# Graph layer on one core: the stores of the count matrix move from ScalarE's queue to SyncE's, with the loads reordered around them

### What does this kernel compute?

```python
h = relu(layernorm(x))
m = h[src] + edge_attr
aggr = segment_sum(m, dst, N)
x = x + (1 + eps) * h + relu(aggr @ W1 + b1) @ W2 + b2
h = relu(layernorm(x))
q, k, v = h[src] @ qW, h[dst] @ kW, h[dst] @ vW          # 4 heads of 24
w = exp(clip(sum(q * k), -10, 10))                       # one per edge and head
w = w / (segment_sum(w, src, N)[src] + 1e-8)
x = x + h + segment_sum(w * v, src, N)
```

### What was edited?

ScalarE no longer issues the stores of the counts. SyncE issues them, each after a wait for the copy, between its loads. The first half of the attributes and the targets of the next tile are loaded in the middle of the tile before it. The node rows and queries of a tile are stored in the tile in which they are made, instead of in the following one. No arithmetic changes.

```diff
@@ SyncE, edge loop
+                def firsts_of(b):
+                    return [sp.value_load(coarse_i[0:1, bass.ds(b * CPT + w, 1)], min_val=0, max_val=E - CWIN)
+                            for w in range(CPT)]
+
+                def load_attr(b, h, firsts):
+                    late(sp, attr_done[h], b)
+                    for w, first in enumerate(firsts):
+                        sp.dma_start(attr_w[:, h, w, :, :].rearrange("p k c -> p (k c)"),
+                                     attr[bass.ds(first, CWIN), :].rearrange("(h p k) c -> h p (k c)", h=2, k=CK)[h]
+                                     ).then_inc(attr_in[h], 16)
+
+                def load_first(b, par):
+                    firsts = firsts_of(b)
+                    late(sp, rel_ready, 2 * b - 2)
+                    load_attr(b, 0, firsts)
+                    for w, first in enumerate(firsts):
+                        sp.dma_start(dst_w[:, par, :, w, :],
+                                     dstf_d[bass.ds(first, CWIN)].rearrange("(h p k) -> p h k", h=2, k=CK)
+                                     ).then_inc(dst_in[par], 16)
+
+                def store_rows(st, at, store):
+
+                    last = min(2 * store + 1, NBATCH - 1)
+                    cols = slice(store * 8 * P, (tiles_of(last)[-1] + 1) * P)
+                    sp.wait_ge(tp_used, st * NBATCH + last + 1)
+                    sp.dma_start(count_rows[at, cols], rowsT[:, store % 4, 0:cols.stop - cols.start]
+                                 ).then_inc(rows_out[store % 4], 16)
+
                 def tile(b, par, windows, turns, node, attend):
+                    if turns:
+                        at = rows_of(sp, b - 1)
                     if windows:
-                        firsts = [sp.value_load(coarse_i[0:1, bass.ds(b * CPT + w, 1)], min_val=0, max_val=E - CWIN)
-                                  for w in range(CPT)]
-                        late(sp, rel_ready, 2 * b - 2)
-                        for h in range(2):
-                            if h == 1 and attend and not (isinstance(b, int) and b == 3):
-                                store_node(b - 4)
-                            late(sp, attr_done[h], b)
-                            for w, first in enumerate(firsts):
-                                sp.dma_start(attr_w[:, h, w, :, :].rearrange("p k c -> p (k c)"),
-                                             attr[bass.ds(first, CWIN), :].rearrange("(h p k) c -> h p (k c)", h=2, k=CK)[h]
-                                             ).then_inc(attr_in[h], 16)
-                            if h == 0:
-                                for w, first in enumerate(firsts):
-                                    sp.dma_start(dst_w[:, par, :, w, :],
-                                                 dstf_d[bass.ds(first, CWIN)].rearrange("(h p k) -> p h k", h=2, k=CK)
-                                                 ).then_inc(dst_in[par], 16)
+                        load_attr(b, 1, firsts_of(b))
                     if node:
                         load_xe(b - 2)
-                    if attend and not windows:
-                        store_node(b - 4)
+                    if turns:
+                        for store in range(2):
+                            store_rows(b - 1, at, store)
+                    if windows and not (isinstance(b, int) and b == NT - 1):
+                        load_first(b + 1, 1 - par)
+                    if turns:
+                        for store in range(2, 4):
+                            store_rows(b - 1, at, store)
+                    if attend:
+                        store_node(b - 3)
+                    if turns:
+                        for store in range(4, NSTORE):
+                            store_rows(b - 1, at, store)
+                load_first(0, 0)
                 all_tiles(sp, tile)
-                store_node(NT - 1)
@@ ScalarE, rows
                     act.activation(rowsT[:, buf, half:half + len(tiles) * P], tp[:, (par + batch) % 2, 0:len(tiles) * P],
                                    ACT.Copy).then_inc(tp_used, 1)
-                    if batch % 2 == 1 or batch == NBATCH - 1:
-                        cols = slice(store * 8 * P, (4 * batch + len(tiles)) * P)
-                        act.wait_ge(tp_used, n + 1)
-                        act.dma_start(count_rows[bass.ds(st * P, P), cols], rowsT[:, buf, 0:cols.stop - cols.start]
-                                      ).then_inc(rows_out[buf], 16)
```

### What did one profiled run look like?

The page is one execution under the profiler, slowest core; times in us unless marked ns, Lnnn a source line. Parts: engine busy times, 40 slices in busy tenths (PEclk is TensorE's granted clock), DMA queues, the critical chain, the costliest instruction groups (busy, mean ns, idle before and its releaser), DMA issues. The chain is left out here.

```text
span 3117.0 us, 75553 instructions
## 1 busy us (share of the span) xinstructions
PE 2256.7 (72%) x23929; PEld 1082.0 (35%) x23929; DVE 2657.8 (85%) x3792; ACT 2354.2 (76%) x3739; POOL 1603.4 (51%) x991
## 2 busy tenths in 40 slices
PE   4388888888888866667666666666666666666666
PEld 3277777777777731111111111111111111111111
DVE  5776777777777759999999999999999999999998
ACT  0376777777777758888878888887888888888887
POOL 1411111111111127777767777777777777777776
PEclk9799999999999979999999999999999999999999
DMA  5587777877777733233323333233332333233232
GB/s 157 143 283 259 267 271 270 275 268 269 269 268 268 271 129 83 83 88 88 85 82 87 85 84 86 84 88 86 87 85 84 85 85 86 82 88 88 86 85 59
DMA packets 325587, 450.06 MB, mean 144 GB/s; under 512 B 119217, under 2 KB 286969, under 8 KB 325331
## 3 DMA queue, kind: packets, MB, share of 16 engines
q1 hardware_dynamic: 265628, 282.06, 31.6%
q10 hardware_dynamic: 58903, 163.27, 14.2%
q0 software_dynamic: 800, 1.64, 0.2%
HBM read 268.78 MB, written 178.07 MB: 143 GB/s over the span
## 5 line engine op out<-in xcount | busy, mean ns | idle before, releaser
L1270 POOL TENSOR_TENSOR wa<-wa,counts 128x896 f32<-128x896 f32 x686 | 1429.2, 2083 | 532.9 <-ACT wa L1250 532.9
L1184 PE MATMUL sca<-qb,kb 32*128 32x448 f32 x2744 | 712.5, 595 | 629.5 <-DVE wa L1318 610.5
L1287 DVE SCALAR_TENSOR_TENSOR wb<-scb,counts 128x896 f32<-128x896 f32 x686 | 749.1, 1092 | 71.3 <-issue 6.8
L1246 ACT ACTIVATE scb<-scb 128x896 f32<-128x896 f32 x686 | 618.8, 902 | 162.7 <-DVE scb L1313 162.7
L1318 DVE TENSOR_SCALAR wa<-sca 128x896 f32<-128x896 f32 x686 | 740.9, 1080 | 0.0
L1184 PE MATMUL scb<-qb,kb 32*128 32x448 f32 x2744 | 712.5, 595 | 0.0
L1250 ACT ACTIVATE wa<-wa 128x896 f32<-128x896 f32 x686 | 652.8, 952 | 17.9
L1197 PE MATMUL acc<-wb,vb 128*32 128x448 f32 x2744 | 656.8, 557 | 2.5 <-POOL wa L1270 2.5
L1197 PE MATMUL acc<-wa,vb 128*32 128x448 f32 x2744 | 656.9, 557 | 0.0
L1184 PEld LDWEIGHTS sca<-qb,kb 32*128 32x128 f32 x2744 | 208.4, 185 | 1180.7 <-DVE wa L1318 1145.2
L930 ACT ACTIVATE slab<-grp 128x392 f16<-128x392 f32 x784 | 380.2, 498 | 233.5 <-PE grp L1034 167.9
(11 more groups left out here) (158 smaller groups left out, 1951.9 us busy)
## 6 DMA issues: line engine op xcount, KB each, us to landing
counts<-count_d SPq DMA_DIRECT2D x686, 224.0 KB, 2.5
count_d<-rowsT ACTq DMA_DIRECT2D x294, 512.0 KB, 3.5
attr_w<-in_edge_attr SPq DMA_DIRECT2D x392, 240.0 KB, 3.9
keys_d<-srct SPq DMA_DIRECT2D x1, 6875.0 KB
dst_w<-dstf_d SPq DMA_DIRECT2D x196, 5.0 KB, 4.3
count_d<-rowsT ACTq DMA_DIRECT2D x49, 64.0 KB, 3.3
q_d<-qt SPq DMA_DIRECT2D x49, 64.0 KB, 3.3
qb<-q_d SPq DMA_DIRECT2D x14, 224.0 KB, 2.6
```

The lines of the kernel that those rows point to most:

```text
L1184: last = pe.matmul(bank, kb[32 * q:32 * q + 32, t * P:(t + 1) * P], qb[32 * q:32 * q + 32, par, :], start=True, stop=True)
L1246: act.activation(scb[:, (par + t) % 2, :, 0:CW], scb[:, (par + t) % 2, :, 0:CW], ACT.Exp, scale=-1.0).then_inc(exp_b, 1)
L1270: pool.tensor_tensor(wa[:, r, :, :], wa[:, r, :, :], cnt[:, t % C, :].unsqueeze(1).to_broadcast([P, 2, CW]), ALU.mult).then_inc(w_a, 1)
L1287: dve.scalar_tensor_tensor(out=wb[:, ring(t), :, :], in0=scb[:, (par + t) % 2, :, 0:CW], scalar=REST_LO, in1=cnt[:, t % C, :].unsqueeze(1) ...
```

### How long did it take before?

| | |
|---|---|
| time, median of 3 runs | 3112.59 us (3110.37 to 3120.61) |
| profiled execution | 3118.88 us, span 3117.0 us |
| prelude and start | to about 170 us |
| edge loop | to about 1,110 us |
| attention | the rest |
| PE busy | 2256.7 us, 72% |
| DVE busy | 2657.8 us, 85% |
| ACT busy | 2354.2 us, 76% |
| POOL busy | 1603.4 us, 51% |
| q1 (SyncE's queue) | 282.06 MB, 31.6% of 16 engines |
| q10 (ScalarE's queue) | 163.27 MB, 14.2% of 16 engines |

### What did the forecast say?

The prediction took TensorE as closest to the limit of the edge loop, 17.3 of 20.0 us a tile. It summed 47 x 1.5 = 70 us, 3112.6 - 70 = 3043 us, range 3015 to 3090 us, attention unchanged.

### What happened to the run time?

New time over old: 1.0164, so slower.

The changed kernel takes 3165.92 us (median of 4, 3164.94 to 3168.73), the kernel before 3111.48 us in the same comparison. The ratio is 1.0164, 95% interval 1.0141 to 1.0186: slower by 54 us, where 3043 us was forecast.

What follows compares the result with a forecast made beforehand.

Steps and rivals of the forecast that it cites:

- That TensorE is closest to the limit of the edge loop, and that ScalarE's stores delay it.: Edge loop: TensorE busy 17.3 of 20.0 us a tile; 2.0 us of its idle is waiting for ScalarE, which issues stores.
- The gain of 1.5 us a tile, 70 us.: Edge loop: three quarters of TensorE's 2.0 us wait for ScalarE goes, 1.5 us in each of 47 tiles, 70 us.
- The 4.3 us a tile: ScalarE in the edge loop: 0.62 us of nothing around each store issue, seven times a tile, which the change takes away.
- About 11 of 18.5 us: SyncE's issues in a tile after the change: 2.5 us for seven stores, 4.5 attr_w, 2.5 dst_w, 1.2 the rest.
- The strongest way to slower, at 3136 us.: Edge loop: stores held back or one queue free rowsT's buffers late, 0.5 us a tile beyond all gains; slower 0.08.
- DMA at 0.85 busy, from 0.79.: DMA: its busy share would rise from 0.79 to about 0.85 with the change.

### Why was the prediction wrong?

**The main cause.** The change fills SyncE's time. A tile's issues (11.9 us), small gaps (1.7 us) and two sets of register loads (7.2 us) make 20.8 us, while the tile had taken 19.95 us. SyncE then waits for nearly nothing (9.8 us in 600, against 222.1 us before) and the others wait for it: targets land late, GpSimd's `rel`, which is made from them, and VectorE's `dst_oh` with them (1.75 us a tile), then TensorE. With the window starts read once a tile and the transfers in the same order the kernel took 3084.8 us, not 3165.9; with a third, unused set 3258.2 us; with the seven stores back on ScalarE 3108.2 us. It takes both, the stores on SyncE and the second set: the stores with one set gain 27.6 us, and the second set with the stores on ScalarE costs nothing at the place that the change gives it. At another place it does cost: put ahead of the first attribute load of the kernel before, where SyncE had at most 1.1 us to spare and that in every second tile, a second set made it 3144.9 us, 32 us slower.

A lower clock is a rival that no run tests by itself. TensorE's granted clock over 600 us of the loop fell from 1.00 to 0.97, and its products took 17.7 us of a tile (510.0 us busy at 20.85 us a tile) instead of 17.3 (520.6 us at 19.95). It is the smaller part of the 0.9 us, and it doesn't set the pace as long as SyncE, which waits for TensorE not at all, needs the whole tile; the dips of the clock vanish, too, over the same 600 us once the window starts are read once a tile (1.00 there).

**That TensorE is closest to the limit of the edge loop, and that ScalarE's stores delay it.** Right for the kernel before. Idle time of TensorE ahead of its `acc` products that ends with ScalarE's copy fell from 31.4 to 19.0 us in 600, and that ahead of `grp` that ends with `slab`, 28.1 us, went.

**The gain of 1.5 us a tile, 70 us.** The sum took three quarters of the 2.0 us a tile for which TensorE waits for ScalarE. Too large, even with SyncE's time mended. The kernel with one set of register loads a tile (3084.8 us) is 23 us faster than the one with the stores on ScalarE (3108.2), 27.6 us faster than before, and runs at 19.30 us a tile against 19.95: 0.65 us, where 1.5 was expected. TensorE's waits for the copies of turned batches fell by less than a third (21.9 us of 31.4 stayed), and 25.2 us in 600 of a new wait, for VectorE behind a still late `rel`, came in. The 4.3 us a tile to be taken from ScalarE were one gap of 0.62 us times seven, and the row of that gap names TensorE's `grp` as what ended it. The waits of the kernel before put 61.1 us in 600, 2.0 us a tile, down to ScalarE's own copies into `rowsT`, for which the stores wait:
```profile
ACT slab L930 <- ACT rowsT L917: 42.6, 59, 1.0
...
ACT rowsT L917 <- ACT rowsT L917: 18.5, 30, 0.6
```

**"About 11 of 18.5 us" for SyncE.** This is the step that failed. The prediction added up SyncE's issues and took the rest of its tile as free. The sum came out near, 11.9 us for 10.7 added up, in part by luck: the seven stores take 4.2 us and not 2.5, and the issue of the queries 1.0 and not 0.4, while the attribute loads take 3.9 and not 4.5, and `dst_w` 2.0 and not 2.5. But a sequencer's time isn't its transfer issues: 8.9 us a tile of register loads, address arithmetic and gaps were put at nothing, although the diff shows `firsts_of` called twice where one list had served both halves. With them SyncE's tile is 20.8 us. The trace of before shows the gap, 607.57 to 611.50 between two issues, in which the set takes 607.6 to 610.2:
```profile
607.24 0.33 SPq L542 DMA_DIRECT2D xe<-xe_d  x1
611.50 2.37 SPq L562 DMA_DIRECT2D attr_w<-in_edge_attr  x4
```
```profile
L554 SPq TENSOR_LOAD <-coarse_i x4: 263/266/277, 607.7 to 609.7; - x4
```

**The strongest way to slower, at 3136 us.** It had stores held back in SyncE's order, or all transfers in one queue, so that the buffers of `rowsT` come free late, and gave any slowdown a chance of 0.08. In the changed kernel ScalarE waited for them only 10.0 us in 600. The mechanism exists: it showed when `dst_w`'s loads were issued sooner, and ScalarE's waits for `rowsT` rose to 73.8 us (3192.3 us). But it isn't what made this change slower.

**DMA at 0.85 busy, from 0.79.** It was 0.76, as fewer tiles were done, and it didn't decide. One queue carried all: with one set of register loads it moved 278 GB/s at 0.81 busy, against 269 to 270 GB/s over two queues before. The Trainium skill, "DMA: Bandwidth & Descriptors", section "Issuing engines are not separate DMA queues", says that the queues of several engines share the same 16 DMA engines and that a second issuing engine saves only the sequencer's time; the traces agree, and here that time was what decided.

### What carries over to other kernels?

Before work is moved to a sequencer that looks idle, add up everything it executes in a period, register loads from SBUF included, and look for the slack ahead of each load that others wait for; the slack of the whole period isn't available there (a second set of four register loads cost 32 us in a kernel whose SyncE waited 7.4 us a tile). When a loop of issues is reordered, cut it so that a value read into registers still serves all its uses: here one cut instead of another was worth 81 us. In one ordered queue, look also at what stands directly ahead of a store whose buffer is soon needed again: with the four small `dst_w` loads moved away from between the large loads and the stores, the stores took 1.0 to 1.3 us longer from issue to landing and the kernels took 26 and 48 us more.

### What did the hardware show that was not expected?

- Most loads into SyncE's registers from SBUF take 0.27 us (262 ns the shortest in the gap shown). In both sets of the tile shown of the changed kernel one load takes far longer (837 and 892 ns), and from 600 to 800 us the longest takes 1248 ns; the kernel before has loads of up to 843 ns there, but in the tile of the earlier trace rows none over 277 ns, though five issues stand ahead of them. What makes a load slow is not shown. With the arithmetic around it a set of four makes gaps of 3.4 and 3.8 us between issues in the tile shown, took 2.6 and 3.1 us in two tiles of the kernel before, and added 2.3 us directly behind another set. The Trainium skill, "DMA: Bandwidth & Descriptors", section "Latency and other measured facts", gives a `tensor_load` a floor of about 600 ns and doesn't say from which memory; the traces show less for most of them, and the measurement decides.
- The issue of the same 64 KB store of queries took 0.37 us before and 1.00 us (936 to 1037 ns) in the changed kernel. With the stores of the counts back on ScalarE it took 0.36 us again, with one set of register loads 0.95 us: it is long where these stores share its queue. Why is not shown.
- After an idle stretch of 2.77 us TensorE's granted clock fell. From 612.5 to 615.6 us its 288-column products take 0.44 us, not 0.29, and over the loop the clock is 0.97 of full speed (2.4 GHz), with 0.83 in some stretches of 10 us that lie partly at the lower level of 1.2 GHz. Before the change it was 0.99 to 1.00 in the same loop. But a fall came without a long idle stretch, too: there 660 to 670 us reads 0.83, and from 650 us to that fall (0.50 granted from 661.7 to 665.1 us) TensorE's longest idle stretch is 0.64 us, with small products of the node MLP behind it. The mean product of `acc` rose from 287 to 296 ns.
